# Tokenizer statistics of an audio tower: one interleaved VectorE instruction for two frames, four GpSimd steps per group in place of ten

## The chip, the cores and the metric

The kernel runs on one core of one Trainium2 chip. The metric is device time in microseconds (us), the median of several executions. All data is float32 unless said otherwise. TensorE is called PE in the profile, VectorE DVE, ScalarE ACT, GpSimd POOL, and the queue of SyncE, which issues the loads, SPq.

## The reference, cut to what matters

`x` is (128, 256, 128): 32768 frames of 128 numbers. Four neighbouring frames make one token. The tokenizer normalizes each frame by itself, and this is the part that the change touches:

```python
def _L0_tok_ref(x, ln_gamma, ln_beta, W, b):
    mean = jnp.mean(x, axis=-1, keepdims=True)
    var = jnp.mean(jnp.square(x - mean), axis=-1, keepdims=True)
    h = (x - mean) * jax.lax.rsqrt(var + 1e-6) * ln_gamma + ln_beta
    h = h.reshape(B, S // 4, 4 * E)                     # four frames, one row of 512
    return gelu(jnp.einsum('bsf,fd->bsd', h, W) + b)    # 8192 tokens of 128

h = tok(x)
h = h + attn(layernorm(h))          # 128 sequences of 64 tokens, 8 heads
h = h + ffn(layernorm(h))           # 6 experts, top 1
```

## The kernel before

The 8192 tokens are 64 tiles of 128 tokens (one token per partition, `NT = 64`), and each tile holds its four frames one after another: `xs[:, slot, j, :]` is frame j of a tile, 128 numbers, so frame j+1 lies 128 elements (512 bytes) further in the same partition. Four tiles are a group (`T = 4`, `NG = 16`). The buffer `xs` has 16 slots, four groups. The kernel has three stages, one after another on each engine: the tokenizer (to about 122 us of the trace), attention with the routing, and the experts.

Each engine runs its own stream. The order within a stream is written out by hand, and semaphores order the streams. `groups` unrolls the first turns, runs the middle ones in a loop of four turns per pass, and unrolls the last ones. In the tokenizer a turn u does this:

- SPq loads a tile's frames (L318), one DMA per tile, once PE has turned the tile that had the slot before (`a_tr`).
- DVE, `body1` at L994: for each of the four tiles t it takes the statistics of group u (four `bn_stats` per tile, L1007), and then normalizes frames 0 and 1 of the same tile number of group u-2 (L1016). Ahead of its first tile it waits until POOL has finished the coefficients of group u-2 (`a_coef`, L1005 and L1013). The `bn_stats` of one frame writes six numbers: count, mean and sum of squared deviations of its even and of its odd elements.
- POOL, `rstd` at L399: joins the two halves of each of the 16 frames of a group into a mean and a variance, raises the variance to the power -0.5 (L416) and multiplies by the mean (L418). It begins with group g once DVE has its statistics and both DVE and ACT have normalized group g-2, whose `rs1` and `nm1` it overwrites (L424 to L426). Each step that reads the one before waits for it; in the loop the wait has a `nop` behind it (L378).
- ACT, `body1` at L572: normalizes frames 2 and 3 (L581), copies the turned tile out of PSUM (L565), and applies Gelu once per group (L570).
- PE, `body1` at L724: turns the four frames of tile t (L733) and multiplies the turned tile t-1 by the weights (`product1`, L713: bias at L709, eight instructions at L720). Tile 0 of a group comes ahead of the last product of the group before, on which ACT's Gelu waits; and tile 2 waits for ACT's normalization, which stands behind that Gelu in ACT's stream.

At three places the first turns differ. Behind turn 0 DVE prepares the weights (L961), behind turn 1 the biases (L970, twelve small steps), and behind turn 3 it takes part in `set_up_gate` (L984): there it waits for a matmul of PE (L747) that stands in PE's stream behind group 1, and PE waits for DVE's answer (L987).

The interleaved form of `bn_stats` is in the kernel already, at two other places. `token_stats` (L1025) takes two tiles of the tokenizer's output at once, whose rows are 134 elements apart:

```python
ins = v_.bn_stats(st2[:, k, i:i + 2, :].rearrange("p j c -> p (j c)"),
                  pair(tok_out[:, bass.ds(g * T + i, 2), 0:D]))    # pair: "p j e -> p e j"
```

The instruction sees 256 elements, of which the even ones are one row and the odd ones the other. Its six numbers are then count, mean and sum of squares of two whole rows, and nothing has to be joined. `row_stats` (L1244) does the same with rows 138 elements apart. POOL's steps for `token_stats` are L452, L453, L455, L457 and L458.

Of the kernel before, what the change touches and what calls it, by code (L numbers as in the profile page):

```python
# [19 lines left out]
ALU = mybir.AluOpType  # L20
# [3 lines left out]
P = 128  # L24
D = 128
TOK = 4
# [13 lines left out]
T = 4  # L40
# [9 lines left out]
EPS_TOK, EPS = 1e-6, 1e-5  # L50
# [27 lines left out]
def need(eng, sem, value):  # L78

    if not isinstance(value, int) or value > 0:  # L80
        eng.wait_ge(sem, value)


def build(nc, x, w_tok, narrow, biases, w_att, w1, w2, cf, ci, rows, out):
    ctx = ExitStack()
    with ctx:
        def sb(name, shape, dt=F32):
            return ctx.enter_context(nc.sbuf_tensor(name, shape, dt))
# [10 lines left out]
        neg_half = cst[:, C_HALF:C_HALF + 16]  # L99
# [31 lines left out]
        tok_out = sb("tok_out", [P, NT, DX])  # L131

        xs = sb("xs", [P, 4 * T, TOK, D])
        st1 = sb("st1", [P, 2, T * TOK, 6])
        sm1 = sb("sm1", [P, 8, T * TOK])
        rs1 = sb("rs1", [P, 2, T * TOK])
        nm1 = sb("nm1", [P, 2, T * TOK])
        x_flat = xs[:, :, :, :].rearrange("p a j e -> p (a j e)")
# [99 lines left out]
            return tok_out[:, bass.ds(n, 1), 0:D].rearrange("p o d -> p (o d)")  # L238


        SMALL1 = 9
        SMALL2 = 4
        SMALL3 = 7
        ARGMAX = 8
# [132 lines left out]
        def _(pool):  # L377
            def after(sem_, value):  # L378


                if not isinstance(value, int):
                    pool.wait_ge(sem_, value)
                    pool.nop(nofuse=True)
                elif value > 0:
                    pool.wait_ge(sem_, value)
# [12 lines left out]

            def rstd(st, sm, n, eps, rs, nm, sem_, v0):  # L399


                me, m2e, mo, m2o = (st[:, :, i] for i in (1, 2, 4, 5))
                pool_ = nc.gpsimd
                pool_.tensor_tensor(sm[:, 0, :], me, mo, ALU.subtract).then_inc(sem_, 1)
                pool_.tensor_tensor(sm[:, 1, :], m2e, m2o, ALU.add).then_inc(sem_, 1)
                pool_.tensor_tensor(sm[:, 4, :], me, mo, ALU.add).then_inc(sem_, 1)
                after(sem_, v0 + 3)
                pool_.tensor_tensor(sm[:, 2, :], sm[:, 0, :], sm[:, 0, :], ALU.mult).then_inc(sem_, 1)
                pool_.tensor_scalar(sm[:, 3, :], sm[:, 1, :], 1.0 / D, eps, ALU.mult, ALU.add).then_inc(sem_, 1)
                pool_.tensor_scalar(sm[:, 7, :], sm[:, 4, :], -0.5, 1.0, ALU.mult, ALU.mult).then_inc(sem_, 1)  # L410
                after(sem_, v0 + 6)
                pool_.tensor_scalar(sm[:, 5, :], sm[:, 2, :], 0.25, 0.0, ALU.mult, ALU.add).then_inc(sem_, 1)
                after(sem_, v0 + 7)
                pool_.tensor_tensor(sm[:, 6, :], sm[:, 5, :], sm[:, 3, :], ALU.add).then_inc(sem_, 1)  # L414
                after(sem_, v0 + 8)
                pool_.tensor_tensor(rs, sm[:, 6, :], neg_half[:, 0:n], ALU.pow).then_inc(sem_, 1)  # L416
                after(sem_, v0 + 9)
                return pool_.tensor_tensor(nm, sm[:, 7, :], rs, ALU.mult)  # L418


            def body1(u, par, runs):
                if runs(1):
                    g, k = u - 1, (par - 1) % 2
                    after(a_stats, g + 1)  # L424
                    after(a_nv, T * (g - 1))
                    after(a_na, T * (g - 1))  # L426
                    rstd(st1[:, k], sm1, T * TOK, EPS_TOK, rs1[:, k, :], nm1[:, k, :], a_small, g * SMALL1
                         ).then_inc(a_coef, 1)
            groups(pool, body1, 1, 4, 4)


# [515 lines left out]
        def _(dve):  # L947
            v_ = nc.vector

            def after(sem_, value):  # L950

                need(dve, sem_, value)
                if not isinstance(value, int):
                    dve.nop(nofuse=True)
# [6 lines left out]
            def set_up_weights():  # L961
                dve.wait_ge(s_cst, 32)
                dve.wait_ge(s_wtok, 16 * 3)
                step(v_.tensor_scalar(beta_bc[:, :], cst[:, C_ONE:C_ONE + P], cols[:, 1:2], None, ALU.mult), 1)
                step(v_.tensor_scalar(w_sc[:, :, :], w_raw[:, :, :], cols[:, 0:1], None, ALU.mult), 2)
                v_.memset(te[:, :, :], 0.0)
                step(v_.memset(bias3[:, :, :], 0.0), 3)
                v_.tensor_scalar(bd_bc[:, :], cst[:, C_ONE:C_ONE + P], cols[:, 3:4], None, ALU.mult)
# [25 lines left out]
            def body1(u, par, runs):  # L994
                if isinstance(u, int) and u == NG:
                    token_stats(0, 0)
                for t in range(T):
                    if runs(0):
                        slot = par * T + t
                        if isinstance(u, int):  # L1000
                            dve.wait_ge(x_in[slot], 16 * (u // 4 + 1))
                        else:
                            dve.wait_ge(x_in[slot], (u - par) * 4 + 16)
                        if t == 0:
                            need(dve, a_coef, u - 1)  # L1005
                        for j in range(TOK):
                            ins = v_.bn_stats(st1[:, par % 2, t * TOK + j, :], xs[:, slot, j, :])  # L1007
                        if t == T - 1:
                            ins.then_inc(a_stats, 1)
                    if runs(2):  # L1010
                        g, k = u - 2, (par - 2) % 2
                        if t == 0:
                            need(dve, a_coef, g + 1)  # L1013
                        for j in (0, 1):
                            x_j, c = xs[:, (par - 2) % 4 * T + t, j, :], t * TOK + j
                            ins = v_.tensor_scalar(x_j, x_j, rs1[:, k, c:c + 1], nm1[:, k, c:c + 1], ALU.mult, ALU.add)  # L1016
                        ins.then_inc(a_nv, 1)
                if isinstance(u, int) and u == 0:
                    set_up_weights()
                if isinstance(u, int) and u == 1:  # L1020
                    set_up_biases()
                if isinstance(u, int) and u == 3:
                    set_up_gate()

            def token_stats(g, k):  # L1025

                need(dve, a_out, g + 1)
                need(dve, b_coef, g - 1)
                for i in range(0, T, 2):
                    ins = v_.bn_stats(st2[:, k, i:i + 2, :].rearrange("p j c -> p (j c)"),  # L1030
                                      pair(tok_out[:, bass.ds(g * T + i, 2), 0:D]))
                ins.then_inc(b_stats, 1)
            groups(dve, body1, 2, 4, 4)


# [339 lines left out]
```

## Time and profile before

| | |
|---|---|
| median of 3 runs | 565.53 us (565.35 to 565.83) |
| profiled execution | 564.0 us |
| its span, first to last instruction | 562.2 us |
| mean granted clock of TensorE | 0.981 |
| busy: PE, DVE, ACT, POOL | 87%, 71%, 63%, 65% |

The span is what the rows are counted in; 1.8 us of the profiled execution lie outside it. A row of a timeline gives the start, the time from the start of the first to the end of the last instruction of a merged run, the engine, the line, the operation, out<-in, the number of instructions, and in brackets the idle time before it with what ended it. Instructions of one engine overlap a little: the mean of one can be more than the distance between two starts.

### The profile page before, as it was taken

To read this page: it belongs to the slowest core of one execution; us is meant where nothing else is said; L and a number is where in the kernel's file an instruction comes from. 1 tells how busy PE (TensorE), PEld (TensorE's weight loads), DVE (VectorE), ACT (ScalarE), POOL (GpSimd) and SP (SyncE) were. 2 spreads that over 40 slices of the span, in tenths; PEclk is the share of its full clock that TensorE was granted. 3 is DMA by queue.
4 is the path that set the end of the run, shared out by engine and by line. 5 is a ranking of instruction groups with operands and counts; after the bars stand their busy time and mean duration, and the time that the engine had idled before them with its cause. 6 is when DMAs were issued, how large, how long until landed. Compare 5 with 4: busy or idle time off the path is not lost.

```text
span 562.2 us, 15528 instructions
## 1 busy us (share of the span) xinstructions
PE 488.4 (87%) x4183; PEld 373.1 (66%) x4184; DVE 400.5 (71%) x1400; ACT 356.3 (63%) x777; POOL 364.7 (65%) x606
## 2 busy tenths in 40 slices
PE   2779999987899999988997889987869999999992
PEld 1679899963445555545554455554559999999991
DVE  6867888724689888889887888889866555555550
ACT  1669999976777676677664767665456455454450
POOL 5747878824444477877776777777576765565662
PEclk9989999997999999999999999999999999999997
DMA  8547666800000000000000000000556322222220
GB/s 318 152 114 178 173 174 187 234 1 1 2 0 3 1 18 14 17 16 21 22 11 11 20 19 15 14 21 11 130 173 184 105 72 67 68 71 61 69 62 6
DMA packets 32636, 39.91 MB, mean 71 GB/s; under 512 B 5296, under 2 KB 19250, under 8 KB 32578
## 3 DMA queue, kind: packets, MB, share of 16 engines
q1 hardware_dynamic: 27648, 30.43, 19.7%
q0 software_dynamic: 4256, 8.53, 4.5%
q8 instruction: 25, 0.41, 0.3%
q10 hardware_dynamic: 674, 0.27, 0.2%
q14 instruction: 33, 0.27, 0.2%
HBM read 29.88 MB, written 9.66 MB: 70 GB/s over the span
## 4 chain that ended last, share of the span: by engine, by line
PE 56%; DVE 19%; issue 10%; ACT 6%; POOL 5%; DMA 1%; SPq 0%; DVEq 0%; POOLq 0%; ACTq 0%
PE bank L807 11%; PE bank L795 11%; PE bank L720 6%; PE bank L840 5%; DVE xs L1230 3%; PE bank L733 3%; POOL rs L416 3%; DVE mx L1259 3%; PE bank L857 3%; PE bank L911 3%; PE bank L898 3%; PE bank L868 3%; PE bank L912 2%; PE bank L822 2%; PE bank L783 2%
## 5 line engine op out<-in xcount | busy, mean ns | idle before, releaser
L436 POOL DMA_INDIRECT rows<-row,pos x64 | 67.6, 1056 | 28.9 <-issue 22.9
L534 POOL DMA_INDIRECT out<-eo_b,er_b x53 | 56.9, 1074 | 41.6 <-DVE eo_b L1201 25.0
L840 PE MATMUL bank<-xs,qt 128*64 128x512 f32 x256 | 70.5, 630 | 6.0 <-DVE xs L1230 5.6
L807 PE MATMUL bank<-w_sb,xs 128*128 x552 | 73.3, 276 | 2.7 <-DVE xn_area L1201 2.3
L720 PE MATMUL bank<-tok_area 128*128 128x128 f32 x512 | 70.5, 282 | 0.0
L1259 DVE TENSOR_REDUCE mx<-bank 128x8 f32<-128x512 f32 x64 | 43.9, 686 | 36.0 <-PE bank L843 32.9
L807 PEld LDWEIGHTS bank<-w_sb,xs 128*128 128x128 f32 x552 | 67.2, 192 | 3.4 <-issue 3.2
L720 PEld LDWEIGHTS bank<-tok_area 128*128 128x128 f32 x512 | 65.3, 196 | 1.5
L644 ACT ACTIVATE pe_<-pr 128x512 f32<-128x512 f32 x64 | 40.1, 627 | 41.0 <-DVE pr L1264 40.7
L636 ACT ACTIVATE pt<-bank 128x512 f32<-128x512 f32 x64 | 38.0, 594 | 43.6 <-PE bank L868 43.3
L1007 DVE BATCH_NORM_STATS2 st<-xs 128x6 f32<-128x128 f32 x256 | 55.0, 278 | 14.6 <-POOL nm L418 9.8
L623 ACT ACTIVATE xs<-bank 128x512 f32<-128x512 f32 x69 | 41.2, 598 | 35.9 <-PE bank L795 35.9
L581 ACT ACTIVATE xs<-xs,nm,rs 128x128 f32<-128x128 f32 x128 | 55.7, 486 | 4.8 <-POOL nm L418 4.7
L795 PE MATMUL bank<-ext,xs 128*128 128x128 f32 x424 | 56.4, 276 | 0.0
L868 PEld LDWEIGHTS bank<-cst,pe_ 128*128 128x128 f32 x256 | 28.1, 142 | 41.7 <-ACT pe_ L644 31.0
L795 PEld LDWEIGHTS bank<-ext,xs 128*128 128x128 f32 x424 | 51.5, 192 | 0.5 <-issue 0.5
L1230 DVE TENSOR_SCALAR xs<-kt,cols 128x512 f32<-128x512 f32 x80 | 44.8, 593 | 9.9 <-ACT kt L652 9.8
L868 PE MATMUL bank<-cst,pe_ 128*128 128x128 f32 x256 | 41.6, 285 | 10.7 <-ACT pe_ L644 10.7
L733 PE MATMUL bank<-cst,xs 128*128 128x128 f32 x256 | 40.8, 284 | 10.9 <-DVE xs L1016 8.2
L416 POOL TENSOR_TENSOR rs<-sm,cst 128x16 f32<-128x16 f32 x16 | 47.0, 2939 | 2.2 <-POOL sm L414 0.3
L618 ACT ACTIVATE ext<-bank,cols 128x128 f32<-128x128 f32 x69 | 25.3, 367 | 32.3 <-PE bank L783 31.4
L1264 DVE TENSOR_TENSOR pr<-bank,mx 128x512 f32<-128x512 f32 x64 | 44.0, 688 | 2.4
(192 smaller groups left out, 1047.9 us busy)
## 6 DMA issues: line engine op xcount, KB each, us to landing
xs<-in_x SPq DMA_DIRECT2D x64, 256.0 KB, 2.8
tok_out<-in_w SPq DMA_DIRECT2D x16, 256.0 KB, 2.8
er_b<-rows SPq DMA_DIRECT2D x53, 66.0 KB
w_sb<-in_w SPq DMA_DIRECT2D x12, 256.0 KB, 5.3
tok_area<-rows SPq DMA_DIRECT2D x16, 66.0 KB, 2.3
rows<-row,pos POOLq DMA_INDIRECT x64, 2.5
out<-eo_b,er_b POOLq DMA_INDIRECT x53, 2.4
rows<-pad SPq DMA_DIRECT2D x12, 66.0 KB
```

The source lines that it names most:

```text
L416: pool_.tensor_tensor(rs, sm[:, 6, :], neg_half[:, 0:n], ALU.pow).then_inc(sem_, 1)
L436: nc.gpsimd.indirect_dma_start(out=rows[:, :], out_offset=bass.IndirectOffsetOnAxis(ap=pos[:, k, t:t + 1], axis=0), in_=row[:, k, t, 0:ROW ...
L534: nc.gpsimd.indirect_dma_start(out=out, out_offset=bass.IndirectOffsetOnAxis(ap=r[:, TOKEN:TOKEN + 1].bitcast(I32), axis=0), in_=o, in_off ...
L581: ins = nc.scalar.activation(xs[:, slot, j, :], xs[:, slot, j, :], ACT.Identity, bias=nm1[:, k, c:c + 1], scale=rs1[:, k, c:c + 1])
L720: ins = mm(bank[6 + k][:, t * D:(t + 1) * D], xt[:, t % 2, j * P:(j + 1) * P], w_sc[:, j, :], start=False, stop=(j == TOK - 1 and t == T - ...
L733: ins = nc.tensor.transpose(bank[4 + t % 2][:, j * P:(j + 1) * P], xs[:, (par - 2) % 4 * T + t, j, :], ident)
L795: ins = mm(dst[:, c * P:(c + 1) * P], w1i[:, c * P:(c + 1) * P], ext[:, on.k(2), :], start=True, stop=True, skip_group_check=True)
L807: ins = mm(dst[:, 0:D], hidt[:, on.k(3), c, :], w2_sb[:, bass.ds(e2, 1), c, :], start=(c == 0), stop=(c == HC - 1))
L840: mm(sc[s * SEQ:(s + 1) * SEQ, :], qt[:, k, c:c + SEQ], kmix[:, k, :, c:c + SEQ], start=True, stop=False, skip_group_check=True)
L868: ins = nc.tensor.transpose(bank[6 + tt % 2][:, hp * P:(hp + 1) * P], pe_[:, tt % 2, hp * P:(hp + 1) * P], ident)
L1230: ins = v_.tensor_scalar(kmix[:, k1, h, :], kt[:, k1, :], mix_sb[:, h:h + 1], None, ALU.mult)
L1259: v_.tensor_reduce(mx[:, t % 2, :], sc, X, ALU.max).then_inc(b_mx, 1)
```

## The change

Two frames of a tile go through one `bn_stats`, interleaved element by element: a read with a step of 128 elements inside and one element outside, 256 elements in all. The six numbers that it writes are count, mean and sum of squared deviations of two whole frames, so `st1` is half as large, and POOL no longer joins halves. `rstd` has four steps in place of ten, and `sm1` has two buffers.

```diff
-        st1 = sb("st1", [P, 2, T * TOK, 6])
-        sm1 = sb("sm1", [P, 8, T * TOK])
+        st1 = sb("st1", [P, 2, T * TOK, 3])
+        sm1 = sb("sm1", [P, 2, 2, T * TOK])
...
-        SMALL1 = 9
+        SMALL1 = 3
...
             def rstd(st, sm, n, eps, rs, nm, sem_, v0):
-                me, m2e, mo, m2o = (st[:, :, i] for i in (1, 2, 4, 5))
-                pool_ = nc.gpsimd
-                pool_.tensor_tensor(sm[:, 0, :], me, mo, ALU.subtract).then_inc(sem_, 1)
-                pool_.tensor_tensor(sm[:, 1, :], m2e, m2o, ALU.add).then_inc(sem_, 1)
-                pool_.tensor_tensor(sm[:, 4, :], me, mo, ALU.add).then_inc(sem_, 1)
+                mean, m2 = st[:, :, 1], st[:, :, 2]
+                nc.gpsimd.tensor_scalar(sm[:, 0, :], m2, 1.0 / D, eps, ALU.mult, ALU.add).then_inc(sem_, 1)
+                nc.gpsimd.tensor_scalar(sm[:, 1, :], mean, -1.0, 1.0, ALU.mult, ALU.mult).then_inc(sem_, 1)
+                after(sem_, v0 + 2)
+                nc.gpsimd.tensor_tensor(rs, sm[:, 0, :], neg_half[:, 0:n], ALU.pow).then_inc(sem_, 1)
                 after(sem_, v0 + 3)
-                pool_.tensor_tensor(sm[:, 2, :], sm[:, 0, :], sm[:, 0, :], ALU.mult).then_inc(sem_, 1)
-                pool_.tensor_scalar(sm[:, 3, :], sm[:, 1, :], 1.0 / D, eps, ALU.mult, ALU.add).then_inc(sem_, 1)
-                pool_.tensor_scalar(sm[:, 7, :], sm[:, 4, :], -0.5, 1.0, ALU.mult, ALU.mult).then_inc(sem_, 1)
-                after(sem_, v0 + 6)
-                pool_.tensor_scalar(sm[:, 5, :], sm[:, 2, :], 0.25, 0.0, ALU.mult, ALU.add).then_inc(sem_, 1)
-                after(sem_, v0 + 7)
-                pool_.tensor_tensor(sm[:, 6, :], sm[:, 5, :], sm[:, 3, :], ALU.add).then_inc(sem_, 1)
-                after(sem_, v0 + 8)
-                pool_.tensor_tensor(rs, sm[:, 6, :], neg_half[:, 0:n], ALU.pow).then_inc(sem_, 1)
-                after(sem_, v0 + 9)
-                return pool_.tensor_tensor(nm, sm[:, 7, :], rs, ALU.mult)
+                return nc.gpsimd.tensor_tensor(nm, sm[:, 1, :], rs, ALU.mult)
...
-                        for j in range(TOK):
-                            ins = v_.bn_stats(st1[:, par % 2, t * TOK + j, :], xs[:, slot, j, :])
+                        for j in range(0, TOK, 2):
+                            c = t * TOK + j
+                            ins = v_.bn_stats(st1[:, par % 2, c:c + 2, :].rearrange("p j c -> p (j c)"),
+                                              xs[:, slot, j:j + 2, :].rearrange("p j e -> p e j"))
```

## Rows read from the trace of the kernel before

**Rows 1.** Windows of the tokenizer: each engine's busy time, clock, DMA share, GB/s.
```profile
core 0: us, PE busy (x) PEld busy (x) DVE busy (x) ACT busy (x) POOL busy (x), PEclk, DMA share, GB/s
28.00:42.00 14.00, 11.01 (x81) 10.66 (x82) 9.38 (x46) 9.78 (x23) 6.80 (x19) 0.88 0.41 114
42.00:56.00 14.00, 13.90 (x119) 13.19 (x117) 10.49 (x49) 13.07 (x31) 10.91 (x21) 1.00 0.72 175
70.00:84.00 14.00, 13.91 (x120) 13.29 (x119) 12.18 (x57) 13.44 (x32) 11.13 (x26) 1.00 0.68 181
```
**Rows 2.** Waits from 38 to 114 us: total, times, longest.
```profile
DVE st L1007 <- POOL nm L418: 9.8, 10, 1.9
```
**Rows 3.** Timeline of a late group: coefficients to PE.
```profile
64.24 0.22 POOL L418 TENSOR_TENSOR nm<-sm,rs 128x16 f32<-128x16 f32 x1
64.57 0.87 DVE L1007 BATCH_NORM_STATS2 st<-xs 128x6 f32<-128x128 f32 x4 [1.13 <-POOL nm L418]
64.59 0.24 POOL L404 TENSOR_TENSOR sm<-st 128x16 f32<-128x16 f32 x1
65.36 0.59 DVE L1016 TENSOR_SCALAR xs<-xs,rs,nm 128x128 f32<-128x128 f32 x2
66.07 0.65 PE L733 MATMUL bank<-cst,xs 128*128 128x128 f32 x4 [0.30 <-DVE xs L1016]
70.14 0.22 POOL L418 TENSOR_TENSOR nm<-sm,rs 128x16 f32<-128x16 f32 x1
```
**Rows 4.** Windows from PE's first tile of one group to the next.
```profile
41.88:47.72 5.84, 5.80 (x51) 5.55 (x50) 4.21 (x21) 5.53 (x13) 4.22 (x8) 1.00 0.73 180
59.72:66.07 6.35, 6.01 (x50) 5.57 (x50) 5.22 (x26) 6.02 (x15) 5.23 (x12) 1.00 0.63 169
107.81:113.56 5.75, 5.75 (x51) 5.55 (x50) 2.35 (x10) 5.59 (x14) 5.18 (x8) 1.00 0.21 49
sum 71.68, PE 70.59 PEld 66.84 DVE 58.40 ACT 67.77 POOL 58.69; mean PE 5.88 PEld 5.57 DVE 4.87 ACT 5.65 POOL 4.89
```
**Rows 5.** Timeline of DVE at the start.
```profile
10.27 3.18 DVE L1007 BATCH_NORM_STATS2 st<-xs 128x6 f32<-128x128 f32 x16
13.37 0.27 DVE L972 COPY bias_f<-bank 128x128 f32<-128x128 f32 x1
16.33 0.87 DVE L1007 BATCH_NORM_STATS2 st<-xs 128x6 f32<-128x128 f32 x4
17.12 0.60 DVE L1016 TENSOR_SCALAR xs<-xs,rs,nm 128x128 f32<-128x128 f32 x2
17.64 0.86 DVE L1007 BATCH_NORM_STATS2 st<-xs 128x6 f32<-128x128 f32 x4
31.92 0.17 DVE L987 SCALAR_TENSOR_TENSOR w_att_sb<-bank,w_att_sb 128x6 f32<-128x6 f32 x1 [5.17 <-PE bank L747]
33.13 0.87 DVE L1007 BATCH_NORM_STATS2 st<-xs 128x6 f32<-128x128 f32 x4
```
**Rows 6.** Two interleaved instructions that follow each other, and the next one.
```profile
215.16 0.74 DVE L1030 BATCH_NORM_STATS2 st<-tok_out 128x6 f32<-128x256 f32 x2
215.82 0.19 DVE L1313 RECIPROCAL rden<-bank 128x8 f32<-128x8 f32 x1
```
**Rows 7.** Lines by form: busy, mean ns; min, median and max of another.
```profile
L1007 DVE BATCH_NORM_STATS2 st<-xs 128x6 f32<-128x128 f32 x256 | 55.0, 278 | 14.6 <-POOL nm L418 9.8 <-DMA xs<-in_x 4.7
L1030 DVE BATCH_NORM_STATS2 st<-tok_out 128x6 f32<-128x256 f32 x4 | 1.5, 412 | 0.0
L1249 DVE BATCH_NORM_STATS2 st<-row x32: 375/418/424, 172.3 to 416.8; 128x6 f32<-128x256 f32 x32
```
**Rows 8.** Timeline of POOL: the four-step form at another place.
```profile
111.98 0.20 POOL L452 TENSOR_SCALAR sm<-st 128x4 f32<-128x4 f32 x1
112.54 1.19 POOL L455 TENSOR_TENSOR rs<-sm,cst 128x4 f32<-128x4 f32 x1
```
**Rows 9.** Timeline of POOL: the last steps of a group in the loop.
```profile
66.64 0.22 POOL L414 TENSOR_TENSOR sm<-sm 128x16 f32<-128x16 f32 x1
67.00 2.99 POOL L416 TENSOR_TENSOR rs<-sm,cst 128x16 f32<-128x16 f32 x1
```
**Rows 10.** Timeline of PE from its first tile on.
```profile
18.01 2.17 PE L733 MATMUL bank<-cst,xs 128*128 128x128 f32 x8 [5.73 <-DVE xs L1016]
20.40 1.92 PE L720 MATMUL bank<-tok_area 128*128 128x128 f32 x8
22.61 1.06 PE L720 MATMUL bank<-tok_area 128*128 128x128 f32 x8
28.84 0.63 PE L733 MATMUL bank<-cst,xs 128*128 128x128 f32 x4 [0.97 <-issue]
34.65 0.65 PE L733 MATMUL bank<-cst,xs 128*128 128x128 f32 x4 [1.90 <-DVE xs L1016]
41.88 0.60 PE L733 MATMUL bank<-cst,xs 128*128 128x128 f32 x4
117.82 0.63 PE L733 MATMUL bank<-cst,xs 128*128 128x128 f32 x4 [1.22 <-issue]
```
**Rows 11.** Windows of PE: busy, granted clock, DMA share, GB/s.
```profile
35.00:36.00 1.00, 1.00 (x11) 0.94 0.00 0
36.00:37.00 1.00, 1.00 (x6) 0.50 0.26 82
38.00:39.00 1.00, 1.00 (x7) 0.50 0.47 37
```

More of the change, by code:

```diff
@@ L426, in body1 @@
                     after(a_na, T * (g - 1))
-                    rstd(st1[:, k], sm1, T * TOK, EPS_TOK, rs1[:, k, :], nm1[:, k, :], a_small, g * SMALL1
+                    rstd(st1[:, k], sm1[:, k], T * TOK, EPS_TOK, rs1[:, k, :], nm1[:, k, :], a_small, g * SMALL1
                          ).then_inc(a_coef, 1)
```

## The prediction

> **What bounds the kernel now.** I first looked at which part of the trace the change can reach. `rstd` and the `bn_stats` of L1007 run only in the tokenizer, which on PE ends near 122 us; attention and experts keep every instruction, so they can only begin earlier or later as a whole. The page's shares of the whole span (PE 87%, DVE 71%, POOL 65%) are means over all stages and say nothing here. So the next view is the windows of the tokenizer [rows 1]. There PE is busy 13.9 of 14 us in the middle, ACT 13.1 to 13.4, DVE and POOL 10.5 to 12.2. Read like that, the change takes work from two engines that have room. At the start PE has room: 11.0 of 14 us from 28 to 42, at a granted clock of 0.88.
>
> The third view, the waits, says that this isn't all [rows 2]: DVE waited ten times for POOL's last step, 9.8 us in total. The timeline of such a place shows what it does [rows 3]. POOL ends a group's coefficients (64.24 + 0.22 = 64.46), DVE begins at once (64.57), its normalization ends at 65.95, PE begins with the group's first tile at 66.07 after 0.30 us of idling; and POOL begins with the next group at once (64.59). POOL works without a gap here: 70.14 - 64.24 = 5.90 us from L418 to L418. So in the loop three things are nearly level: PE's own stream, ACT, and the chain POOL, DVE and ACT. Which one is behind in a group is read from the distance between PE's first tiles [rows 4]: twelve such distances sum to 71.68 us, mean 5.97. They are 5.84, 6.02, 5.98, 6.35, 5.90, 5.87, 5.95, 6.35, 5.90, 5.88, 5.89 and 5.75 (the first, the fourth and the last are shown). The two of 6.35 hold a visible wait for the coefficients. The first, 5.84, follows on a start where POOL wasn't yet late, with PE busy 5.80 of it: I take it for what PE, with its detour over ACT's Gelu, needs.
>
> **POOL's part of the change.** In the loop a group costs POOL about 5.87 us from L404 to the end of L418 (64.59 to 70.36) [rows 3]. After: two `tensor_scalar` and the wait ahead of the power. The four-step form stands in the trace with 4 elements: 112.54 - 111.98 = 0.56 us to the start of the power, without the loop's `nop` [rows 8]. With it a step that waits starts 0.36 us after the one before (67.00 - 66.64), against 0.56 / 2 = 0.28, so 0.63 us [rows 9]. The power itself stays at 16 elements, 70.14 - 67.00 = 3.14 us to the start of L418, which takes 0.22 [rows 3, 9]. Sum 4.0 us; 1.8 less per group, some 29 us over 16 groups. Nothing of it is on the path by itself: POOL only gates DVE and ACT. With 4.0 us against a group of 5.84 it has 1.8 us of room, and the 9.8 us of waits go.
>
> **DVE's part.** Sixteen singles take 3.18 us, so with 0.278 for the last one the others start (3.18 - 0.28) / 15 = 0.19 us apart [rows 5, 7]. The interleaved form: 0.74 for two, each 0.412, so 0.33 apart, and the instruction behind starts 0.66 after the first [rows 6, 7]. Two singles 0.39, one pair 0.33: DVE saves 0.06 per pair; measured on a tile, L1016 starts 0.79 us behind the first single (17.12 - 16.33) and would start 0.66 behind the first pair, so 0.13 per tile and 0.52 per group [rows 5, 6]. A tile now repeats every 17.64 - 16.33 = 1.31 us, a group takes 5.2, after the change 4.7. That is under PE's 5.84 by 1.1 us, so in the loop it is worth nothing. If the cover went, it would still be a gain.
>
> The price of a pair whose halves lie 128 elements apart isn't in the trace. The nearest rows have 134 elements (L1030, 0.412) and 138 (L1249, median 0.418), with no trend between them, and 128 more elements cost 0.412 - 0.278 = 0.134 us, as much as contiguous ones would at one per cycle of that slope [rows 7]. From below I bound it by these 0.33 us of spacing, from above by two elements' time for each, 0.33 + 256 x 0.134 / 128 = 0.60. I take 0.33.
>
> The trace's rows with steps of 536 and 552 bytes show 0.41 to 0.42 us for 256 elements [rows 7]. The Trainium skill ("SBUF — State Buffer", section "Door 1: The DMA port swizzle") says that SBUF has lines of 16 bytes and each access that moves to a new line pays a penalty. By it an interleaved read, which jumps 512 bytes at every element, should be slow, and DVE could become the bound; by the rows there is no such penalty. I go by the rows, and keep the rule's outcome as the rival on the other side.
>
> **The start.** PE waits 5.73 us for DVE's first normalization and begins at 18.01 [rows 10]. Ahead of it in DVE's stream lie group 1's sixteen singles, the biases, and group 2's first tile [rows 5]. Eight pairs take 7 x 0.33 + 0.41 = 2.72 in place of 3.18, 0.46 less; the bias steps follow at once (13.37) and move with it; the first tile saves 0.13. POOL's coefficients of group 0, which come 1.7 us earlier, were there anyway. So PE begins 0.59 us earlier. It begins slow, though: eight products take 1.92 us at 20.40 and 1.06 at 22.61 [rows 10]. If the time of the speed-up stays where it is, an earlier start at half speed is worth half, 0.3; if it moves along, 0.6. I take 0.4.
>
> Next, PE's group 1 runs behind ACT's Gelu table and moves along. DVE stands still until PE's L747 (31.92 after 5.17 us of idling), then does its gate steps and one tile's statistics, and PE, after 1.90 us, has its tile at 34.65 [rows 5, 10]. The tile's statistics save 0.13 again. Start: 0.4 + 0.13 = 0.5 us, between 0.4 and 0.7.
>
> **The loop.** From PE's first tile of group 3 (41.88) to that of group 15 the twelve distances become eleven of 5.84 and one of 5.75: 70.0 in place of 71.7, 1.7 us less [rows 4, 10]. Nothing for POOL's 29 and DVE's 8 us beyond that, because PE stands behind them. Loads: 169 to 181 GB/s at a share of 0.63 to 0.73 of the DMA engines, and they are gated by PE's progress, so a pace 2% faster doesn't strain them [rows 1, 4]. The end of the tokenizer (1.22 us of PE idle at 117.82) waits for ACT, not for POOL or DVE, and moves as a whole [rows 10].
>
> **Sum.** 0.5 + 1.7 = 2.2 us. The profiled execution, 564.0 us (span 562.2 and 1.8 around it), becomes 561.8. The median of the runs stands 1.5 us over the profiled one; 565.5 - 2.2 = 563.3.
>
> **Rivals.**
> - *The clock dip goes.* PE idles 1.90 us ahead of 34.65 (and a little more around the gate's tiny matmuls), and the granted clock is 0.50 (1.2 GHz) from just before 36 to about 39 [rows 10, 11]. From 34.65 to 41.88 group 2 takes 7.23 us where 5.84 is usual: 1.4 lost. After shorter gaps, 0.97 at 28.84 and 1.22 at 117.82, no dip is seen [rows 10]. The gap itself shrinks by only 0.13, but what PE did around it shifts. Without the dip: 2.2 + 1.4 = 3.6, 561.9 us. The Trainium skill ("TensorE: Matmul & The Clock Gate", section "What's actually happening") says recent activity sets the clock; the dip behind the long gap agrees with that.
> - *The loop is bound anyway.* ACT is busy 5.5 to 6.0 us of a group, and 5.84 may have been a lucky group: five others without a visible wait are 5.87 to 5.90 [rows 4]. If PE and ACT together need about 5.95, only the start is left: 0.5 us, 565.0, within 0.2%. Against it: the longer ones mostly stand where PE's first tile followed closely on DVE.
> - *Slower: the interleaved read takes two elements' time.* At 0.60 per pair DVE needs 4.7 + 8 x 0.27 = 6.9 us per group and becomes the bound: (6.9 - 5.97) x 12 = 11 us, and 1.6 more at the start (8 x 0.27 - 0.59): 578 us. It decides from where DVE's group passes 5.84, that is a pair of 0.33 + 1.14 / 8 = 0.47 us, and costs time from 5.97, a pair of 0.49. Against it speak L1030 and L1249.
> - *The change does less than it says* can't be: the instructions counted away are on the page.
>
> **How the numbers follow.** A difference of 0.2% (1.1 us) is what a measurement of this kernel can tell from none. Forecast 0.55; dip gone 0.2; loop bound anyway 0.14; slower read 0.06; 0.05 for stages behind that fall otherwise, either way by about 1 us. Faster takes the first two and a part of the last, 0.76; same 0.16; slower 0.08. Range: down to the dip's case with the start at its best, 565.5 - 0.7 - 1.7 - 1.4 = 561.7, and 0.3 for spread, 561.4; up to the case of the start alone with 0.2 for spread, 565.2. The slower read stays outside. Predicted 563.3.
>
> **What would show it.** L1007 with 128 instructions of 0.41 us; DVE busy some 8 us less; POOL some 29 us less, L418 to the next first step with gaps; no wait of DVE for POOL in the loop; PE's first tile at 17.4 to 17.7; first tiles 5.84 apart; the tokenizer 2.2 us shorter and the rest of equal length. It is wrong if a pair takes over 0.5 us, if first tiles stay 5.95 apart, or if the dip at 36 us moves.

## The result, and the profile after

| | before | changed | |
|---|---|---|---|
| first measurement, median | 565.68 us (565.35 to 566.51, 4 executions) | 560.20 us (559.52 to 560.95, 4 executions) | ratio 0.9901, 95% interval 0.9884 to 0.9918 |
| profiled execution | 564.0 us | 560.11 us | 3.9 us less |
| its span | 562.2 us | 558.3 us | 3.9 us less |
| mean granted clock | 0.981 | 0.978 | |

The kernel became faster by 1.0%, and the prediction (563.3, range 561.4 to 565.2) missed it on the low side. Two later measurements of the same changed kernel, each beside new executions of the kernel before on the same chip, gave 0.9944 (0.9924 to 0.9964) and 0.9929 (0.9910 to 0.9949), so the first one is at the far end of what the change does; more on that below. Executions in the chip's slower state (one of those reported here, 591.9 us in e5) are left out of medians and ratios.

The first view is again PE's windows from the first tile of a group to the next, the view of [rows 4]. The lines are those of groups 3, 8 and 14, and the last line sums all twelve.

```profile
core 0: us, PE busy (x) PEld busy (x) DVE busy (x) ACT busy (x) POOL busy (x), PEclk, DMA share, GB/s
39.31:45.16 5.85, 5.81 (x52) 5.56 (x51) 5.40 (x19) 5.60 (x14) 3.72 (x5) 1.00 0.66 184
...
68.53:74.37 5.84, 5.79 (x51) 5.55 (x50) 4.54 (x17) 5.58 (x14) 3.70 (x5) 1.00 0.57 177
...
103.59:109.34 5.75, 5.75 (x51) 5.55 (x50) 2.82 (x10) 5.58 (x14) 4.59 (x9) 1.00 0.19 44
sum 70.03, PE 69.55 PEld 66.65 DVE 55.85 ACT 67.06 POOL 44.61; mean PE 5.80 PEld 5.55 DVE 4.65 ACT 5.59 POOL 3.72
```

Twelve distances sum to 70.03 us (71.68 before), each 5.84 or 5.85 and the last 5.75. The long ones are gone. POOL's timeline in the loop, the one of [rows 3], now has a gap:

```profile
61.23 0.21 POOL L402 TENSOR_SCALAR sm<-st 128x16 f32<-128x16 f32 x1 [1.88 <-ACT xs L570]
61.52 0.21 POOL L403 TENSOR_SCALAR sm<-st 128x16 f32<-128x16 f32 x1
61.87 2.91 POOL L405 TENSOR_TENSOR rs<-sm,cst 128x16 f32<-128x16 f32 x1
64.92 0.22 POOL L407 TENSOR_TENSOR nm<-sm,rs 128x16 f32<-128x16 f32 x1
```

A group costs POOL 64.92 + 0.22 - 61.23 = 3.91 us (5.87 before), and then it waits about 1.9 us for ACT, which has yet to read the coefficients it would overwrite. The waits of the loop (38 to 114 us; total, times, longest) hold a surprise, beside [rows 2]:

```profile
POOL sm L402 <- ACT xs L570: 22.8, 11, 4.9
DVE st L997 <- POOL nm L407: 9.9, 10, 1.3
```

DVE waits for POOL as long as before, 9.9 us. It is no longer a wait that PE feels: DVE runs ahead, POOL waits for ACT, ACT goes at PE's pace, and what DVE waits for is that pace. A wait's total doesn't say whether it is on the path; here only PE's distances do.

The statistics, by line and form (busy us, mean ns; beside [rows 7]):

```profile
L997 DVE BATCH_NORM_STATS2 st<-xs 128x6 f32<-128x256 f32 x128 | 48.2, 420 | 14.4 <-POOL nm L407 9.9 <-DMA xs<-in_x 4.4
```

The start, DVE's timeline (beside [rows 5]) and then PE's (beside [rows 10]):

```profile
9.57 2.73 DVE L997 BATCH_NORM_STATS2 st<-xs 128x6 f32<-128x256 f32 x8
12.22 0.27 DVE L961 COPY bias_f<-bank 128x128 f32<-128x128 f32 x1
15.17 0.76 DVE L997 BATCH_NORM_STATS2 st<-xs 128x6 f32<-128x256 f32 x2
15.85 0.58 DVE L1007 TENSOR_SCALAR xs<-xs,rs,nm 128x128 f32<-128x128 f32 x2
```
```profile
16.73 2.06 PE L722 MATMUL bank<-cst,xs 128*128 128x128 f32 x8 [5.06 <-DVE xs L1007]
33.42 0.65 PE L722 MATMUL bank<-cst,xs 128*128 128x128 f32 x4 [1.78 <-DVE xs L1007]
39.31 0.60 PE L722 MATMUL bank<-cst,xs 128*128 128x128 f32 x4
113.60 0.63 PE L722 MATMUL bank<-cst,xs 128*128 128x128 f32 x4 [1.22 <-issue]
```

Eight pairs take 2.73 us (sixteen singles 3.18), and from a tile's first pair to L1007 are 15.85 - 15.17 = 0.68 us (0.79). PE's first tile is at 16.73 and no longer at 18.01, 1.28 earlier, but 0.62 of that is when the constants landed: ACT's first copy from them (L559, L548 after) starts at 8.72 in the profile before and at 8.10 here. Group 2 takes 39.31 - 33.42 = 5.89 us (7.23 before): there is no clock dip in this profile, as two windows of PE (busy, clock, DMA share, GB/s) show:

```profile
34.00:36.00 2.00, 2.00 (x19) 1.00 0.33 86
36.00:38.00 2.00, 1.96 (x18) 1.00 0.68 180
```

So PE's first matmul of attention (L911 before, L900 after) comes at 117.73 us in place of 121.96, 4.2 us earlier. The rest of the span seems unchanged, 440.6 us against 440.2. That turns out to hide differences that nearly cancel.

### The profile page after: what moved, and what is told of

It reads as the page before. It is cut to its first block, busy times and chain, and to the rows that moved or that the text cites. A ratio compares the mean times of both kernels' runs of the same rounds, so it can differ in the third digit from the quotient of the medians.

```text
span 558.3 us, 15232 instructions
## 1 busy us (share of the span) xinstructions
PE 488.7 (88%) x4183; PEld 373.1 (67%) x4184; DVE 394.7 (71%) x1272; ACT 355.4 (64%) x777; POOL 344.2 (62%) x510
## 4 chain that ended last, share of the span: by engine, by line
PE 66%; DVE 18%; issue 7%; ACT 5%; DMA 1%; SPq 0%; DVEq 0%; POOL 0%; ACTq 0%; POOLq 0%
PE bank L796 11%; PE bank L784 11%; PE bank L709 11%; PE bank L829 6%; PE bank L722 6%; DVE xs L1221 4%; PE bank L887 3%; PE bank L900 3%; PE bank L857 3%; PE bank L846 3%; DVE mx L1250 3%; PE bank L901 2%; PE bank L811 2%; PE bank L772 2%; DVE vb L1284 2%
## 5 line engine op out<-in xcount | busy, mean ns | idle before, releaser
L997 DVE BATCH_NORM_STATS2 st<-xs 128x6 f32<-128x256 f32 x128 | 48.2, 420 | 14.4 <-POOL nm L407 9.9
L857 PEld LDWEIGHTS bank<-cst,pe_ 128*128 128x128 f32 x256 | 28.1, 142 | 41.2 <-ACT pe_ L633 29.3
L857 PE MATMUL bank<-cst,pe_ 128*128 128x128 f32 x256 | 41.5, 285 | 9.7 <-ACT pe_ L633 9.7
```

Of the source, the lines that this page charges most:

```text
L857: ins = nc.tensor.transpose(bank[6 + tt % 2][:, hp * P:(hp + 1) * P], pe_[:, tt % 2, hp * P:(hp + 1) * P], ident)
L997: ins = v_.bn_stats(st1[:, par % 2, c:c + 2, :].rearrange("p j c -> p (j c)"), xs[:, slot, j:j + 2, :].rearrange("p j e -> p e j"))
```

## The experiments

Each experiment was timed beside executions of the kernel before on its chip. "Ratio" is to those executions.

**Is the missing dip the change's doing, and how large is the gain?** Both kernels again, unchanged.

> The changed kernel once more. Its first profiled execution had no clock dip in the tokenizer, PE's first tiles 5.84 us apart, and a median 5.5 us below the kernel before, where the two profiled executions differ by 3.9. Theory A (the missing dip belongs to the change: the gap of PE ahead of group 2 is now 1.78 us and not 1.90): no dip in this profile either, ratio 0.990 to 0.992. Theory B (the dip comes and goes by chance from execution to execution, and the first profile happened to be without one): a dip may be back, and single times scatter by 1.4 us or more.

> The kernel before once more, unchanged. Theory A: the dip at 36 us stands here again, ratio 1.000. Theory B: it may be gone, and the single times scatter by 1.4 us. Either way the spread of start times, by when the constants land (8.1 us in the profile after, 8.7 in the one before), is to be read from this second profile: if that 0.6 us belongs to the change, the constants land at 8.7 here; if it is chance, anywhere from 8.0 to 8.8.

Changed: 560.96 us (560.44 to 562.36), ratio 0.9944 (0.9924 to 0.9964). Before: 564.17 us, ratio 1.0001 (0.9984 to 1.0017). The dip stands in the changed kernel's profile too, behind a gap of 1.79 us:

```profile
34.00:36.00 2.00, 2.00 (x12) 0.55 0.36 85
36.00:38.00 2.00, 2.00 (x12) 0.60 0.56 134
```

Theory A falls: the dip comes and goes with the execution. The constants landed at 8.05 us in the kernel before here, so their time is chance as well. What isn't chance is the distance from the constants to PE's first tile: 9.29, 9.20 and 9.21 us in three profiles of the kernel before (the one ahead of the prediction, this one and e10), 8.63, 8.64 and 8.62 in three of the changed one.

**Which half does it?** In the first kernel GpSimd gets its ten steps back, four of them on numbers that don't enter the result, and the interleaved statistics stay (against the changed kernel, cut):

```diff
-                nc.gpsimd.tensor_scalar(sm[:, 0, :], m2, 1.0 / D, eps, ALU.mult, ALU.add).then_inc(sem_, 1)
-                nc.gpsimd.tensor_scalar(sm[:, 1, :], mean, -1.0, 1.0, ALU.mult, ALU.mult).then_inc(sem_, 1)
-                after(sem_, v0 + 2)
...
+                pool_.tensor_tensor(sm[:, 0, :], mean, m2, ALU.subtract).then_inc(sem_, 1)
+                pool_.tensor_tensor(sm[:, 1, :], mean, m2, ALU.add).then_inc(sem_, 1)
+                pool_.tensor_tensor(sm[:, 4, :], mean, mean, ALU.add).then_inc(sem_, 1)
+                after(sem_, v0 + 3)
...
```

> VectorE's half of the change alone: the interleaved instruction stays, GpSimd does ten steps again (the same kinds and sizes, six of them on numbers that don't matter; the result is the reference's). If GpSimd's chain is what set the loop, the loop stays at 5.97 us per group and only the start gains: 0.5 to 0.6 us, with the dip gone 1.9 to 2.0, ratio 0.9965 to 0.999. If VectorE's time was the bound, the loop falls to 5.84 here: ratio 0.992 to 0.996.

In the second the singles stay and GpSimd has four steps. It takes the statistics of each frame's even elements for those of the whole frame, so its normalization is off (against the kernel before, cut):

```diff
-                me, m2e, mo, m2o = (st[:, :, i] for i in (1, 2, 4, 5))
...
+                mean, m2 = st[:, :, 1], st[:, :, 2]
+                nc.gpsimd.tensor_scalar(sm[:, 0, :], m2, 2.0 / D, eps, ALU.mult, ALU.add).then_inc(sem_, 1)
...
```

> GpSimd's half alone: four steps, but VectorE takes sixteen single statistics per group as before. The statistics used are those of the even elements of each frame, so the normalization is off by their sampling error; all instructions but GpSimd's are those of before. If GpSimd's chain set the loop, the loop falls to 5.84 us per group: 1.7 us less, start unchanged, ratio about 0.997, and 0.9945 if the dip goes too. If both halves are needed, the loop stays near 5.97 and the ratio is 0.999 to 1.001.

| | median | ratio | PE's first tile after the constants | loop, 12 distances |
|---|---|---|---|---|
| e3, VectorE's half | 561.91 | 0.9953 (0.9937 to 0.9968) | 8.62 | 71.25 |
| e4, GpSimd's half | 562.53 | 0.9972 (0.9954 to 0.9990) | 9.21 | 70.03 |

The loop is GpSimd's: e4 has it at 70.03, exactly the changed kernel's, with sixteen singles. With GpSimd at ten steps, in e3, the first three distances are 5.84 and 5.85, and then it falls behind. The fourth, and what ends it, in e3's trace (window as above, then the timeline of POOL, DVE and PE):

```profile
57.35:63.77 6.42, 6.00 (x52) 5.56 (x50) 4.82 (x17) 5.97 (x15) 5.23 (x13) 1.00 0.67 171
```
```profile
62.00 0.22 POOL L417 TENSOR_TENSOR nm<-sm,rs 128x16 f32<-128x16 f32 x1
62.33 0.76 DVE L1007 BATCH_NORM_STATS2 st<-xs 128x6 f32<-128x256 f32 x2 [1.60 <-POOL nm L417]
63.77 0.65 PE L732 MATMUL bank<-cst,xs 128*128 128x128 f32 x4 [0.38 <-DVE xs L1017]
```

The start is VectorE's, as forecast. But e3 gained 2.3 us at its median (2.6 by the ratio) where start and loop account for 0.6 + 0.1 + 0.4 = 1.1, and its ratio lies below what was expected. e4 gained 1.7 (1.6 by the ratio), where the loop accounts for 1.6. So there is something else in VectorE's half, of about 1.2 us.

**Is the gap what makes the dip?** PE's first gate matmul is put one group earlier, and VectorE's last three gate steps behind the loop, so that VectorE no longer stands still in between. Once for either kernel:

```diff
+                if isinstance(u, int) and u == 2:
+                    gate_sum()                       # L747, until now the first line of gate_weights
                 if isinstance(u, int) and u == 3:
                     gate_weights()                   # L749, L750
...
                 if isinstance(u, int) and u == NG:
+                    set_up_gate_2()                  # L988 to L992
                     token_stats(0, 0)
```

> The kernel before, with PE's first gate matmul one group earlier and VectorE's last three gate steps moved behind the loop: VectorE no longer stands still there, so PE's gap of 1.90 us ahead of group 2 should be gone. Theory A (the dip of the clock is made by that gap, and by chance in which executions): no dip, 1.9 us less for the gap and 1.4 us where there was a dip: 560.9 to 562.4 against 564.2 for before, ratio 0.994 to 0.997, with less scatter. Theory C (the gap is covered, something else of group 2 waits next): PE's group 2 starts no earlier than 34.0 and the ratio is 0.998 to 1.001.

> The changed kernel with the same edit. Theory A: 1.8 us less for the gap and, where the dip was in some executions, up to 1.4 us more: 557.8 to 559.2, ratio 0.989 to 0.991 to before; loop at 5.84 per group as in the changed kernel. If the edit also gives VectorE and GpSimd their head start back earlier and nothing else, the two kernels differ by the change's permanent part alone, 2.3 us: this one is 2.3 us below the other kernel of this call.

e5: 561.5 us, ratio 0.9953 (0.9937 to 0.9970). e6: 557.48 us (557.16 to 558.25), ratio 0.9882 (0.9858 to 0.9905). Between the two lie 4.0 us and not the 2.3 expected. In e6 PE's tile 8 follows on the gate's matmuls without idling:

```profile
30.22 0.37 PE L743 MATMUL bank<-w_att_sb,bd_bc 128*128 128x6 f32 x2
30.44 0.64 PE L722 MATMUL bank<-cst,xs 128*128 128x128 f32 x4
```

Group 2 takes 5.88 us in both, and the distance from group 1 to group 2 falls from 9.8 and 9.7 to 7.17. The opposite, two memsets of 512 elements behind VectorE's gate steps:

```diff
                 v_.tensor_copy(bdx[:, 0, 0:D], bias_f[:, 1, :]).then_inc(s_gate, 1)
+                for i in range(2):
+                    v_.memset(pr[:, i, :, :], 1.0)
```

> The changed kernel with two memsets of 512 elements behind the gate steps of VectorE, some 1.1 us: PE's gap ahead of group 2 grows from 1.78 to 2.9 us. Theory A (a longer gap makes the dip certain, a gap of 1.8 to 1.9 makes it in some executions): the dip in the profile, 1.1 us for the gap and about 0.7 us in the mean for dips that weren't there: 562 to 563, ratio 0.9965 to 0.998. Theory B (the dip has nothing to do with the gap's length): 1.1 us more than the changed kernel, dip or no dip, 562.0.

561.83 us, ratio 0.9964 (0.9948 to 0.9981). The gap is 2.74 us, group 2 takes 7.24, and all twelve executions have the same mean clock of 0.976, where the changed kernel has 0.976 in some and 0.978 in others (561.2 to 562.4 and 560.4 to 561.2 in e1). The profiles of the changed kernel with the dip have 0.976, the one without has 0.978. The median lies 0.9 us above the changed kernel's 560.9, where a gap longer by 1 us alone would give as much, so the time doesn't decide between the two theories. With no gap no profile has the dip (e5, e6 and the repeats of e6 below). Behind a gap of 1.8 to 1.9 us without filler, eight of twelve profiles have it, with 7.23 or 7.24 us for group 2 (the kernel before, e1, e2, e8, e9, e10, e16, e17), and four don't, with 5.89 or 5.90 (the changed kernel's first, e3, e4, e11).

**Does the jumping read cost?** The same instruction reads its 256 elements in order; the statistics are then not those of single frames, and the normalization is off.

```diff
-    xs[:, slot, j:j + 2, :].rearrange("p j e -> p e j"))
+    xs[:, slot, j:j + 2, :].rearrange("p j e -> p (j e)"))
```

> The changed kernel, but the statistics read their 256 elements one after another instead of interleaved; the numbers are then those of the even and odd elements of two frames together, so the normalization is off, and every instruction has the size it had. If a read that jumps 512 bytes at each element costs time, this instruction is shorter than 0.420 us; if not, 0.410 to 0.422, and the total is that of the changed kernel, 560.5 to 561.5, ratio 0.993 to 0.995.

```profile
L997 DVE BATCH_NORM_STATS2 st<-xs 128x6 f32<-128x256 f32 x128 | 47.5, 416 | 16.4 <-POOL nm L407 11.6 <-DMA xs<-in_x 4.8
```

416 against 420 ns, 561.08 us, ratio 0.9942 (0.9921 to 0.9963). The jump costs 4 ns per instruction and nothing in time.

**Repeats, and the start.** Both kernels a third time, the changed one with one memset of 512 elements at the head of `set_up_biases`, and e6 again.

> The changed kernel a third time, for its single times and a further profile. Permanent part by the profiles so far: 0.65 us at PE's start, 0.12 at group 2, 1.6 in the loop, 2.4 in all. Theory D (the first measurement's 5.5 us were 2.4 plus luck in how often the clock dipped in its four and three executions): ratio 0.993 to 0.9965 here. Theory E (the change also makes dips rarer, so that its gain is 3.3 us or more in the mean): ratio 0.992 to 0.995, median 560.5 to 561.2, and no time above 562.5.

> The kernel before a third time, for its profile. Its times so far fall into two clusters, 562.4 to 564.2 at a mean granted clock of 0.981 and 564.0 to 566.1 at 0.978, and all profiles of it were of the first. Theory D: a profile of the second cluster shows one more stretch at half clock outside the tokenizer, and 1.5 to 2 us more there. Ratio 1.000 either way.

> The changed kernel with one memset of 512 elements ahead of VectorE's bias steps, 0.5 us: PE's first tile is as late after the constants as before (9.15 us, changed kernel 8.63). If a start earlier by 0.6 us is worth its full length, this run is 0.5 us above the changed kernel of this call; worth half, 0.25; if the start does more than move the rest (it changes when the clock rises), 1 us or more. The loop stays at 5.84.

> The changed kernel with the early gate once more: 1.8 us of gap gone and no dip in any execution: 557.2 to 558.6, ratio 0.987 to 0.991, scatter below 1.5 us.

e9: 560.79 us, ratio 0.9929 (0.9910 to 0.9949). e10: 564.83 us, ratio 1.0004 (0.9984 to 1.0024). e11: 561.09 us, ratio 0.9940 (0.9916 to 0.9963), PE's first tile 9.13 us after the constants; 0.3 above e9, which is far inside the intervals, so it doesn't decide between half and full worth. e9 has no time above 561.22 and fits theory E, a gain of 3.3 us or more; theory D's range begins at a ratio of 0.993. e12: 558.18 us, ratio 0.9880 (0.9860 to 0.9900). The profile of e10 has one stretch at half clock more, at 418 to 422 us, but the part of its span behind the tokenizer is only 0.3 to 0.8 us longer than in the other two: theory D's 1.5 to 2 us for it isn't borne out.

**With the clock held up?** Matmuls into an unused bank fill PE's idle time ahead of the first weights, ahead of the first tile and, in e13 and e14, behind the gate steps.

```diff
+            fill(cst, 2, 2)              # two of 128x512, two of 128x128
             pe.wait_ge(s_set, SET_UP)
...
+                fill(cst, 1, 3)          # behind L750
```

> The kernel before with matmuls into an unused bank in PE's idle time: ahead of the first weights, between the biases and the first tile, and behind the gate steps. If the slow start and the dip are made by PE's idling, PE's first two groups take 13.4 us or so and not 16.7, group 2 takes 5.84 and not 7.23, in every execution: 1.5 to 3 us less, 561.3 to 563, ratio 0.995 to 0.9975. If not, ratio 1.000.

> The changed kernel with the same fillers. Theory D (the permanent part is 2.3 us and the rest is chance of the clock in the tokenizer's first 40 us): 2.2 to 2.5 us below the other filled kernel, PE's first tile 0.6 us earlier after the constants, loop 1.6 us shorter. Theory E (the change gains a further 1 us somewhere): 3.2 us or more below it.

> The changed kernel with the early gate, and fillers ahead of the first tile alone. Another 1 to 2 us below the changed kernel with the early gate (557.5 to 558.2), where the slow start cost it 1.7 to 2: 556 to 557, ratio 0.984 to 0.987.

e13: 564.86 us, ratio 0.9991 (0.9971 to 1.0011). e14: 558.99 us, ratio 0.9905 (0.9885 to 0.9925). e15: 557.25 us, ratio 0.9870 (0.9845 to 0.9895), short of the further 1 to 2 us expected; in its profile the clock is at half at 11 to 14 and again at 18 to 21 us. The filler worked at group 2 (5.89 in both), and not for sure at the start: in e14 the distance from group 0 to group 1 fell to 5.23 us, in e13 it stayed at 6.98, since the clock was down at 20 to 23 us in spite of it. So the comparison isn't free of chance, as it was meant to be. Between the two medians lie 5.9 us, though (4.9 by the ratios), on theory E's side, and behind the tokenizer the two profiles differ by 2 us.

**What differs in attention?** PE's L911 comes once per group there. From the third of its distances on, they can be compared one by one: up to the eleventh all kernels agree within 0.4 us. The twelfth, in e10 and in the changed kernel (PE's timeline):

```profile
302.05 1.12 PE L911 MATMUL bank<-xn_area,w_att_sb 128*128 128x512 f32 x2
...
321.46 1.13 PE L911 MATMUL bank<-xn_area,w_att_sb 128*128 128x512 f32 x2
```
```profile
298.15 1.13 PE L900 MATMUL bank<-xn_area,w_att_sb 128*128 128x512 f32 x2
...
315.57 1.13 PE L900 MATMUL bank<-xn_area,w_att_sb 128*128 128x512 f32 x2
```

19.41 us against 17.42. In e10 VectorE stands still there (its timeline, and the DMA queues between 300 and 304 us: packets, MB, share):

```profile
300.72 0.26 DVE L1328 TENSOR_TENSOR ctxn<-bank,rden 128x128 f32<-128x128 f32 x1
303.63 0.69 DVE L1259 TENSOR_REDUCE mx<-bank 128x8 f32<-128x512 f32 x1 [2.65 <-issue]
```
```profile
q14 instruction: 1, 0.01, 0.7%
```

and at the same turn of the changed kernel it doesn't:

```profile
297.25 0.69 DVE L1250 TENSOR_REDUCE mx<-bank 128x8 f32<-128x512 f32 x1 [0.18 <-PE bank L832]
```

The 2.65 us wait for no semaphore ("issue"). L1259 is the first instruction of the second pass of VectorE's attention loop, and the only transfer between 300 and 304 us is a packet of a queue that carries instructions. In all seven profiles with sixteen singles one such packet starts 1.0 to 1.3 us behind the branch that ends the first pass and another 3.4 to 3.7 us behind it (301.70 and 304.11 in e10, branch at 300.71). In the thirteen with pairs none starts between that branch and the end of the second pass (296.8 to 366.8 us in the changed kernel's first). The stall is 2.65 to 2.9 us in all seven profiles with sixteen singles (before, e2, e10, e4, e5, e13, e17) and in none with pairs. The page has 33 packets of that queue before, 32 in e4, 28 in e3, 27 in the changed kernel. The changed kernel has two distances there that are 0.4 and 0.3 us longer than before. From the third to the last distance, before: 224.11, 224.32 and 223.99 us; changed: 222.67, 222.79 and 222.70. So attention's distances are 1.4 us shorter.

That isn't all gain. From PE's first L911 to the end of the span are 440.2, 440.7 and 441.0 us before and 440.6, 440.5 and 440.2 after, 0.2 less in the mean. What goes back stands beside stretches at half clock. From PE's last L868 to the end are 157.8, 157.8 and 158.5 us before, 158.6, 158.7 and 158.6 after. Two windows of PE in e1, near 408 and 418 us, and one long one in e2:

```profile
406.30:409.60 3.30, 3.30 (x18) 0.50 0.64 181
416.50:419.90 3.40, 3.35 (x21) 0.50 0.54 136
```
```profile
394.00:554.00 160.00, 148.94 (x1337) 1.00 0.34 94
```

Over all twenty profiles this part takes 157.4 to 157.8 us where no such stretch stands in it but the one of the last 6 to 8 us, which all have (five profiles), 158.2 to 158.7 with one more (six) and 158.6 to 159.2 with two more (nine). All thirteen with pairs have one or two more, of the seven with singles two have one. Whether the change brings them on or the executions drew them isn't shown. The changed kernel's first profile has besides a longer stretch, from 383 to 390 us, and there loses 0.9 us between the last L900 and the last L857 (31.0 us against 30.1); and attention's first two distances, left out above, take 27.5 to 28.7 us together over all profiles.

Is it the place of the loop in VectorE's program? The pairs make it 64 instructions shorter ahead of and within the tokenizer's loop. No-operations at its head should restore the place:

```diff
             v_ = nc.vector
+            for _ in range(64):
+                dve.nop(nofuse=True)
```

> The changed kernel with 64 no-operations at the head of VectorE's program, executed while it waits for the first frames (3.4 us). The attention loop then stands where it stood in the program of the kernel before. Theory F (the stall of 2.8 us is code loading, set by the place of the loop in the program): the stall is back, the twelfth distance between PE's L911 matmuls (L900 in the changed kernel) is 19.5 us and not 17.4, the two of 17.85 and 17.82 go, and the total is about 1.3 us above the changed kernel, 562. Against F: no stall, 560.8.

> The kernel before with the same 64 no-operations: the loop moves to a place that neither kernel had. By theory F the stall changes: it is gone, shorter, or at another turn, and the total is anywhere from 2 us less to 1 us more than before, with unchanged start and tokenizer loop (71.6). If the stall belongs to the statistics, it stays at 2.7 to 2.9 us at the same turn.

> The changed kernel with the early gate and 32 no-operations: by theory F a third place of the loop. The best version had two distances in attention that were 0.4 us long; they may go (557.0) or the stall may come (559). Tokenizer as in the best version.

e16: 561.24 us, ratio 0.9937 (0.9917 to 0.9958), no stall. e17: 564.67 us, ratio 1.0004 (0.9988 to 1.0019), the stall of 2.7 us at the same turn. e18: 557.94 us, ratio 0.9886 (0.9863 to 0.9909), attention as in e6. Read as planned this speaks against theory F. But the pages count 15232 and 15528 instructions as without them, and the queue moves 27 and 33 packets as without them. No trace shows a no-operation, not even those that the kernel has in its loops, so it can't be seen that these reached the program at all. Instructions that are seen do move something: with one or two memsets more in VectorE's stream (e11, e7) the ninth distance of attention falls back from 17.85 to 17.46 us, and with the no-operations (e16, e18) it stays. The packets and this speak for the loading of instructions as the cause of the stall, but no run here brings the stall back with pairs or takes it away with singles. The cause stays open between the place or length of the program and something else in the singles.

## Why the prediction was wrong, by its own steps

- **The loop, with 5.84 us taken for what PE "with its detour over ACT's Gelu, needs": right.** 70.0 us forecast for the twelve, 70.03 measured in all three profiles of the changed kernel, and e4 shows that GpSimd's chain alone decides it.
- **POOL's cost: right.** 4.0 us forecast, 3.91 measured. "No wait of DVE for POOL in the loop" was wrong: 9.9 us stay, off the path. In busy time POOL lost 20.5 us (364.7 to 344.2) and DVE 5.8 (400.5 to 394.7), less than the 29 and 8 of the forecast, which counted whole stretches of a chain with their pauses.
- **The pair's price: right.** 0.412 forecast, 0.420 measured, and e8 bounds the jump at 4 ns. The rule of the Trainium skill ("SBUF — State Buffer", section "Door 1: The DMA port swizzle") that each move to a new line of 16 bytes pays a penalty isn't borne out for this instruction.
- **The start: right.** 0.59 us from the constants to PE's first tile forecast, 0.57 to 0.66 measured. What PE makes of it until group 1 scatters by 1 us or more with the moment of its speed-up (6.1 to 7.8 us from group 0 to group 1 over all kernels without filler), so the 0.4 for it could not be tested. Group 2's first tile: 0.13 forecast, 9.81 - 9.70 = 0.11 measured.
- **"Attention and experts keep every instruction, so they can only begin earlier or later as a whole": this step failed.** They keep every instruction, and attention's distances still became 1.4 us shorter, where a stall of VectorE of 2.8 us is gone; and the part behind attention became 0.6 longer, beside stretches at half clock. In the three profiles of each kernel 0.2 us of it are left; by the medians the changed kernel gains 3.5 us where start and loop give 2.3, and e3 and e4 put such a surplus, 1.2 us, on VectorE's half, where the stall goes. The stall stood in the trace as one row of idle time with the releaser "issue". No row of the prediction looks at the waits of attention. Why the stall goes is open.
- **The sum against the runs: this failed too.** "The median of the runs stands 1.5 us over the profiled one" took three executions for the kernel. Over 126 executions of the kernel before, beside the experiments and as e2 and e10, the median is 564.3 us, the lowest 562.2 and the highest 567.3; only 29 are at 565.35 or above, where all four of the first measurement are. By repeats the changed kernel's median is 560.9 (12 executions, e1 and e9). The difference is 3.5 us. Of it 0.6 + 0.1 + 1.6 = 2.3 stand in every trace of the tokenizer; behind it are 0.2 by the three profiles of each kernel and up to 1.4 by attention's distances alone. The further 2 us of the first measurement are which executions it drew, and that is chance. So the 3.1 us between 563.3 and 560.2 are 1.2 of a base taken too high, 1.2 of a gain put too low and 0.7 of luck in the changed kernel's four executions.
- **The dip as a rival with 0.2: wrongly put.** It was treated as a property of either kernel. It is one of an execution, as long as there is a gap of 1.8 us; a gap of 2.74 had it in the one profile, with one mean clock in all twelve executions, and no gap had it in none. The allowance of 0.3 us for spread in the range had no row behind it; one such dip is 1.4 us.

From the median of the many the forecast of 2.2 us gives 562.1, and with the whole 1.4 of attention 560.7; 560.9 was measured.

## What to carry to other kernels

When several chains are nearly level, compare the distances of one landmark on the bounding engine: the shortest one that follows on a start without a wait is the floor, and it forecast the loop here to 0.03 us, while the totals of waits misled. Look through the whole trace for idle time that waits for nothing; here a stall that waits for no semaphore went with an edit in another stage. Three executions don't place a median, and a gap of PE behind which the clock may or may not dip is worth removing for itself, as in e6 and e12 (557.5 and 558.2 us, ratio 0.988).

## What the runs showed of the hardware that was not expected

- VectorE stood still for 2.65 to 2.9 us at the start of the second pass of a long loop, with an instruction packet starting 1.0 to 1.3 us behind the loop's branch, in seven profiles of seven with singles. In thirteen of thirteen with pairs there was neither.
- The landing time of the same constants moved by 0.9 us between executions (8.05 to 8.95), and the distance from PE's group 0 to group 1 by up to 1.7 us: 6.10 us in e9, where eight products take 1.33 us at 19.34, and 7.82 in e4, where they still take 1.71 at 22.20.
- One stretch at half clock (0.50 granted, 1.2 GHz) among the experts went with 158.2 to 158.7 us from PE's last L868 to the end in place of 157.4 to 157.8; one at group 2, where PE is the bound, went with 7.23 or 7.24 us in place of 5.89.
